# The expert mix from group 4 on as three products of rounded halves

## The diff under test

Groups 0 to 3 keep the full-precision mix. From group 4 on, x is split by ScalarE into a rounded half `x_hi` and by GpSimd into the remainder `x_lo`; the mixing matrices are split once, into `mix_w_hi` (ScalarE) and `mix_w_lo` (VectorE), and GpSimd places both halves of each 32x32 matrix, eight copies a group in place of four. `mix` is then three float32r matmuls for each of the four pieces of x: hi by hi, hi by lo, lo by hi. The new blocks are cleared by two more memsets of VectorE at the start.

```diff
-        blocks = sb("blocks", [P, BLOCK_BUFS, P])
+        mix_w_hi = sb("mix_w_hi", [P, NUM_COND, C], F32R)
+        mix_w_lo = sb("mix_w_lo", [P, NUM_COND, C], F32R)
+        blocks = sb("blocks", [P, EXACT_MIX, P])
+        blocks_hi = sb("blocks_hi", [P, BLOCK_BUFS, P], F32R)
+        blocks_lo = sb("blocks_lo", [P, BLOCK_BUFS, P], F32R)
+        x_hi = [sb(f"x_hi{i}", [P, T], F32R) for i in range(2)]
+        x_lo = [sb(f"x_lo{i}", [P, T], F32R) for i in range(2)]
...
-                if g >= BLOCK_BUFS:
+                if g == EXACT_MIX:
+                    pool.wait_ge(block_halves_zeroed, 1)
+                    pool.wait_ge(mix_w_hi_ready, 1)
+                    pool.wait_ge(mix_w_lo_ready, 1)
+                if g >= EXACT_MIX + BLOCK_BUFS:
                     pool.wait_ge(mixed, g - BLOCK_BUFS + 1)
                 for b in range(b0, BATCHES):
                     own = slice(b * C, (b + 1) * C)
-                    last = nc.gpsimd.tensor_copy(blocks[own, g % BLOCK_BUFS, own],
-                                                 mix_w[own, bass.ds(picks[b], 1), :].rearrange("p a d -> p (a d)"))
+                    if g < EXACT_MIX:
+                        last = nc.gpsimd.tensor_copy(
+                            blocks[own, g, own], mix_w[own, bass.ds(picks[b], 1), :].rearrange("p a d -> p (a d)"))
+                    else:
+                        nc.gpsimd.tensor_copy(
+                            blocks_hi[own, g % BLOCK_BUFS, own],
+                            mix_w_hi[own, bass.ds(picks[b], 1), :].rearrange("p a d -> p (a d)"))
+                        last = nc.gpsimd.tensor_copy(
+                            blocks_lo[own, g % BLOCK_BUFS, own],
+                            mix_w_lo[own, bass.ds(picks[b], 1), :].rearrange("p a d -> p (a d)"))
                 last.then_inc(blocks_placed, 1)
+
+            def split_x(g):
+                n = g - EXACT_MIX
+                pool.wait_ge(blocks_placed, g + 1)
+                pool.wait_ge(x_hi_ready, n + 1)
+                if n > 1:
+                    pool.wait_ge(mixed, g - 1)
+                nc.gpsimd.tensor_tensor(x_lo[n % 2][:], x_all[:, g, :], x_hi[n % 2][:].bitcast(F32), ALU.subtract
+                                        ).then_inc(x_lo_ready, 1)
+                pool.wait_ge(x_lo_ready, n + 1)
...
-            for g in range(3, GROUPS):
+            place(3, 0)
+            for g in range(EXACT_MIX, GROUPS):
                 place(g, 0)
+                split_x(g)
...
+            def split_x(g):
+                n = g - EXACT_MIX
+                act.wait_ge(x_loaded[g], 16)
+                if n > 1:
+                    act.wait_ge(mixed, g - 1)
+                nc.scalar.copy(x_hi[n % 2][:], x_all[:, g, :]).then_inc(x_hi_ready, 1)
...
             turned_hi(0)
+            nc.scalar.copy(mix_w_hi[:], mix_w[:]).then_inc(mix_w_hi_ready, 1)
+            split_x(EXACT_MIX)
             for g in range(1, GROUPS):
                 gate_ratio(g)
                 if g + 2 < GROUPS:
                     mixed_hi(g + 2)
                 turned_hi(g)
+                if g + 4 < GROUPS:
+                    split_x(g + 4)
...
+            nc.vector.memset(blocks_hi[:].bitcast(F32), 0.0)
+            nc.vector.memset(blocks_lo[:].bitcast(F32), 0.0).then_inc(block_halves_zeroed, 1)
...
+            dve.wait_ge(mix_w_hi_ready, 1)
+            nc.vector.tensor_tensor(mix_w_lo[:], mix_w[:], mix_w_hi[:].bitcast(F32), ALU.subtract
+                                    ).then_inc(mix_w_lo_ready, 1)
...
             def mix(g):
-                pe.wait_ge(x_loaded[g], 16)
+                n = g - EXACT_MIX
+                if n < 0:
+                    pe.wait_ge(x_loaded[g], 16)
+                else:
+                    pe.wait_ge(x_lo_ready, n + 1)
                 pe.wait_ge(blocks_placed, g + 1)
                 if g == 0:
                     pe.wait_ge(first_placed, 1)
                 if g > 1:
                     pe.wait_ge(y_lo_ready, g - 1)
                 for k in range(TC):
-                    last = nc.tensor.matmul(yT_ps[g % 2][:, k, :], x_all[:, g, k * P:(k + 1) * P],
-                                            blocks[:, g % BLOCK_BUFS, :], start=True, stop=True)
+                    cols = slice(k * P, (k + 1) * P)
+                    if n < 0:
+                        last = nc.tensor.matmul(yT_ps[g % 2][:, k, :], x_all[:, g, cols], blocks[:, g, :],
+                                                start=True, stop=True)
+                        continue
+                    nc.tensor.matmul(yT_ps[g % 2][:, k, :], x_hi[n % 2][:, cols], blocks_hi[:, g % BLOCK_BUFS, :],
+                                     start=True, stop=False)
+                    nc.tensor.matmul(yT_ps[g % 2][:, k, :], x_hi[n % 2][:, cols], blocks_lo[:, g % BLOCK_BUFS, :],
+                                     start=False, stop=False)
+                    last = nc.tensor.matmul(yT_ps[g % 2][:, k, :], x_lo[n % 2][:, cols],
+                                            blocks_hi[:, g % BLOCK_BUFS, :], start=False, stop=True)
                 last.then_inc(mixed, 1)
```

More of the change, by code:

```diff
@@ L19 @@
 Y_BUFS = 3
+EXACT_MIX = 4
 def mixed_lora_ffn(nc, x, condition, mix_weights, base_wT, hl_wT, lora_b, out):
@@ L95, in mixed_lora_ffn @@
         blocks_zeroed = sem("blocks_zeroed")
+        block_halves_zeroed = sem("block_halves_zeroed")
+        mix_w_hi_ready = sem("mix_w_hi_ready")
+        mix_w_lo_ready = sem("mix_w_lo_ready")
+        x_hi_ready = sem("x_hi_ready")
+        x_lo_ready = sem("x_lo_ready")
         cond_loaded = sem("cond_loaded")
```

## The program it belongs to

```python
# x (64, 32, 512); condition (64,) in 0..15; weights (16, 32, 32)
W = weights[condition]
y = jnp.einsum('bct,bcd->bdt', x, W)          # the mix
xf = y.reshape(B * S, 512)                    # 2048 rows
base = xf @ base_W.T                          # 512 x 512
logits = xf @ gate_W.T                        # 28 experts
top_vals, top_idx = jax.lax.top_k(logits, 2)
top_probs = jax.nn.softmax(top_vals)
gate_full = zeros((2048, 28)).at[rows, top_idx].add(top_probs)
h = jnp.einsum('nd,erd->ner', xf, lora_A)     # rank 8 for each expert
h = h * (gate_full * 2)[:, :, None]
out = x + base + jnp.einsum('ner,eor->no', h, lora_B)
```

## The kernel as it stood

| what | value |
|---|---|
| time, median of 3 | 119.25 us (119.03 to 120.0) |
| profiled execution, its own time | 119.06 us |
| its span in the profile | 117.3 us |
| TensorE matmul busy | 112.4 us (96%) |
| TensorE weight load busy | 96.9 us (83%) |
| VectorE busy | 61.1 us (52%) |
| ScalarE busy | 27.5 us (23%) |
| GpSimd busy | 18.3 us (16%) |
| chain that ended last, TensorE's share | 86% |
| of it, the mix | 10% |
| granted TensorE clock | 1.0 of full speed |

### Its profile

How to read it: one execution, slowest core, us unless ns; L and a number is a source line. 1 busy time by engine, 2 the same in 40 slices (tenths; PEclk the granted TensorE clock), 3 DMA queues, 4 the chain that set the end, 5 groups by cost and what they waited for, 6 DMA issues and landing times.

```text
span 117.3 us, 2039 instructions
## 1 busy us (share of the span) xinstructions
PE 112.4 (96%) x666; PEld 96.9 (83%) x666; DVE 61.1 (52%) x202; ACT 27.5 (23%) x72; POOL 18.3 (16%) x72
## 2 busy tenths in 40 slices
PE   5999699999999999999999999999999999999990
PEld 2688398989898898989889898989889898988890
DVE  2175782644728263653827264562926274473641
ACT  4079430212112040212103030212204021211110
POOL 3517783202001020202002020200000000000000
PEclk9999999999999999999999999999999999999999
DMA  2999999302002020201102020200202020100204
GB/s 97 316 343 347 308 386 386 126 0 78 14 0 89 6 89 0 89 0 41 57 0 89 0 89 0 89 3 10 85 0 89 0 89 6 73 16 0 89 29 150
DMA packets 6267, 10.79 MB, mean 92 GB/s; under 512 B 658, under 2 KB 1426, under 8 KB 6258
## 3 DMA queue, kind: packets, MB, share of 16 engines
q1 hardware_dynamic: 6256, 10.68, 26.1%
q10 hardware_dynamic: 2, 0.00, 0.0%
HBM read 6.48 MB, written 4.19 MB: 91 GB/s over the span
## 4 chain that ended last, share of the span: by engine, by line
PE 86%; DMA 5%; SPq 3%; DVE 2%; ACT 1%; issue 1%; DVEq 0%
PE out_ps L432 12%; PE out_ps L422 12%; PE out_ps L424 12%; PE yT_ps L394 10%; PE out_ps L453 6%; PE out_ps L457 6%; PE out_ps L455 6%; PE hl_ps L406 6%; PE hl_ps L409 6%; PE hl_ps L413 6%; DMA base_w<-base_wT 5%; PE gT_ps L443 3%; SPq L163 1%; SPq L146 1%; SPq L150 1%
## 5 line engine op out<-in xcount | busy, mean ns | idle before, releaser
L422 PE MATMUL out_ps<-base_w_hi,y_hi 128*128 128x512 f32 (+1 forms) x68 | 25.8, 383 | 0.0
L424 PE MATMUL out_ps<-base_w_hi,y_lo 128*128 128x512 f32 (+1 forms) x68 | 25.5, 379 | 0.0
L324 DVE TENSOR_TENSOR result<-out_ps,x_all 128x512 f32<-128x512 f32 x15 | 10.4, 691 | 28.8 <-PE out_ps L457 28.8
L190 POOL COPY blocks<-mix_w 32x32 f32 x62 | 14.2, 230 | 53.7 <-PE yT_ps L394 48.6
L224 ACT CAST y_hi<-yT_ps 128x512 fp32r<-128x512 f32 x16 | 9.4, 586 | 53.4 <-PE yT_ps L394 53.4
L394 PEld LDWEIGHTS yT_ps<-blocks,x_all 128*128 128x128 f32 x128 | 17.4, 200 | 2.1 <-DMA x_all<-x 0.9
L432 PE MATMUL out_ps<-base_w_lo,y_hi 128*128 128x512 f32 (+1 forms) x68 | 18.1, 382 | 0.9 <-DVE base_w_lo L343 0.8
L394 PE MATMUL yT_ps<-blocks,x_all 128*128 128x128 f32 x128 | 17.8, 284 | 0.2 <-DMA x_all<-x 0.2
L276 DVE TENSOR_TENSOR y_lo<-yT_ps,y_hi 128x512 fp32r<-128x512 f32 x16 | 11.0, 690 | 10.7 <-ACT y_hi L224 10.7
L432 PEld LDWEIGHTS out_ps<-base_w_lo,y_hi 128*128 128x128 f32 x68 | 12.3, 188 | 4.1 <-DVE base_w_lo L343 1.2
L422 PEld LDWEIGHTS out_ps<-base_w_hi,y_hi 128*128 128x128 f32 x68 | 12.8, 188 | 2.2 <-ACT base_w_hi L250 0.4
(11 more groups left out here) (39 smaller groups left out, 97.3 us busy)
## 6 DMA issues: line engine op xcount, KB each, us to landing
x_all<-x SPq DMA_DIRECT2D x16, 256.0 KB, 7.6
out<-result SPq DMA_DIRECT2D x15, 256.0 KB, 2.0
base_w<-base_wT SPq DMA_DIRECT2D x4, 256.0 KB, 5.4
hl_w<-hl_wT SPq DMA_DIRECT2D x2, 252.0 KB, 4.4
lb<-lora_b SPq DMA_DIRECT2D x1, 448.0 KB, 7.7
mix_w<-mix_weights SPq DMA_DIRECT2D x1, 256.0 KB, 2.7
out<-result SPq DMA_DIRECT2D x2, 128.0 KB, 1.7
cond<-condition ACTq DMA_DIRECT2D x1, 0.2 KB
```

The lines of the kernel that those rows point to most:

```text
L190: last = nc.gpsimd.tensor_copy(blocks[own, g % BLOCK_BUFS, own], mix_w[own, bass.ds(picks[b], 1), :].rearrange("p a d -> p (a d)"))
L422: nc.tensor.matmul(out_ps[bank][:, cols], y_hi[i][:, k, :], base_w_hi[:, k, cols], start=(k == 0), stop=False)
L424: nc.tensor.matmul(out_ps[bank][:, cols], y_lo[i][:, k, :], base_w_hi[:, k, cols], start=False, stop=False)
```

## On the chip

Change in run time: +4.8%.

The changed kernel took 125.22 us (median of 4, 123.93 to 125.72) against 119.34 us before (median of 4, 119.03 to 120.0): a ratio of 1.0484, 95% interval 1.0436 to 1.0532. It is slower by 4.8%. The profiled execution took 125.72 us, its span is 123.9 us.

A forecast was written before the change was run, and what follows sets the result against it. TensorE, busy throughout the steady state, was taken to bound the kernel. Twelve weight loads a mix add 0.44 to 0.51 us in each of twelve groups, 5.3 to 6.1 us in all, giving 125.0 us, range 123.4 to 126.3.

The forecast's parts named there:

- TensorE bounds the steady state: In seven steady microseconds TensorE is busy for all seven, VectorE for 3.5, ScalarE 1.3 and GpSimd 0.8.
- the cast, the copies and the subtraction fit beside it: Other engines' new work per group fits beside TensorE, if the subtraction takes less than about 4 us a group.
- the one-off splits: Splitting done once falls into idle time of ScalarE and VectorE; nothing was added for it.
- the weight load is a floor of 0.111 to 0.117 us under each pair: In the mix, a 128-column load takes at least 0.111 to 0.117 us, not shrinking with the moving columns.
- twelve such pairs cost 1.33 to 1.40 us a mix: Twelve loads set the mix's time: 0.44 to 0.51 us more a group, 5.3 to 6.1 us over twelve groups.
- nothing else would be added: Only the mix's 5.3 to 6.1 us were added; nothing for the one-off splits.
- Its middle: The central forecast for the whole kernel: 125.0 us, in a range of 123.4 to 126.3.
- The way to the other side: Mix loads hide entirely behind matmuls: 0.14 us saved twelve times, 117.6 us; faster by over 1% had chance 0.12.
- the 0.75 of that sum: Twelve 128-column matmuls of a mix at column speed, about 0.06 us each, put at 0.75 us.

The follow-up runs named there:

- second set: The changed kernel run again without edit, on another chip beside the kernel before: 124.48 us (median of 6), a ratio of 1.044.

## Review

### Why the prediction was right, and where its sum was off

The prediction was 125.0 us; 125.22 were measured, and 124.48 in a second set.

The main cause: after the change every 128-column piece of x is loaded into TensorE three times a mix instead of twice, and with rounded halves each load of 128 stationary columns holds TensorE for 0.11 us, however few columns are moved through it. A pair of load and full-precision matmul had taken as long. Twelve pairs took 1.29 us where eight had taken 0.89, the period of a group went from 6.667 to 7.096 us, and twelve groups make the 5.1 us by which the last result came later. With the third product alone left out, and all the splitting kept, the kernel took 119.0 us, as before the change (119.25). With the moving columns of each matmul halved and the pairs doubled, the pairs stayed 0.11 us apart and the kernel took 142.12 us. With the stationary columns halved (half of the mixed rows not computed, and so half the output partitions of each product not written) and as many instructions as in the changed kernel, the pairs stood 0.06 us apart and the kernel took 118.3 us.

By the Trainium skill, "TensorE: Matmul & The Clock Gate", section "LDWEIGHTS (loading the stationary operand)", a load takes about P/1.2 ns, where P is the number of stationary columns: 107 ns for 128 and 53 ns for 64. By that rule, the traces agree: 0.112 us between pairs with 128 stationary columns and 0.06 us with 64, though the latter is also near what 128 moving columns would take at the pace of a 512-column matmul (0.23/4 = 0.057 us), so that case does not tell which of the two limits it. The same page, section "Weight-path perf modes — Fast Weight Load (FWL) and DoubleRow", has a faster load switched on only for 128 weights of a type other than FP32. In these traces a load of 128 columns took 191 to 192 ns with float32r data and 191 ns with full float32, so rounding to float32r did not bring a faster one.

Point by point:

- That TensorE bounds the steady state, and that the cast, the copies and the subtraction fit beside it: right. GpSimd's subtraction took 1.29 us each, under the 4 us allowed, and the kernel with the split work but eight pairs was not slower than before.
- That the one-off splits fall into idle time: right. TensorE's last wait, on VectorE's share of the base weights, ended at 14.16 us against 14.18 before, and after it TensorE waited for no other engine.
- That the weight load is a floor of 0.111 to 0.117 us under each pair: borne out, at its low end, 0.112 us. The trace of the kernel before, from which it was taken, did not show it, and there was luck in that. The 0.111 us were read off full-precision pairs, and those take 0.11 us even where the load is hidden; the pairs of 252 moving columns, 0.117 us each, do not tell columns from load either. Only the edits of the changed kernel separate them.
- That twelve such pairs cost 1.33 to 1.40 us a mix, 0.44 to 0.51 us more, 5.3 to 6.1 us in all: somewhat too large. The first load of each mix hides behind the 512-column matmul ahead of it, so a mix costs 1.29 us, 0.40 more than before; the step a group was 0.43 us, with 0.03 us in the pieces behind the mix, and the sum 5.1 us.
- That nothing else would be added: not quite. The time behind the last result was 3.7 and 3.0 us in the two profiles of the changed kernel, each of them the slowest execution of its set, and 2.2 us before and in the three edited kernels. From before to after, 5.9 us of median difference in the first set and 5.3 in the second stand against the 5.1 of the steady state. The rest varies between executions. In both long ends a transfer of the instruction queue of about 1.5 us fell among the last stores, which landed late, and in none of the 2.2 us ends; no run tested whether it is the cause, which stays open. It isn't the length of the program as such: the kernel with half the stationary columns has the same 2280 instructions, and its span ended 115.9 - 113.72 = 2.2 us after its last result, and the one with twice the pairs has 2568 and ended 2.2 us after its own.

So it is in part luck that the forecast landed within 0.3 us. Its middle put the mix at about 5.7 us, 0.6 more than the 5.1 measured, and it left out the end, which made up for that.

The way to the other side, matmuls of 128 columns at column speed with their loads hidden, would have needed pairs 0.06 us apart. (Twelve of them are 0.72 us, not the 0.75 of that sum.) In these runs that pace appears only with half the stationary columns, where twelve pairs took 0.72 us, and in the first pair of a rounded mix.

### What to carry to other kernels

When a full-precision product is taken apart into passes of rounded halves, count the weight loads and not only the columns. With 128 moving columns, the full-precision product runs as two pairs of 0.111 us each, and three rounded passes are three pairs of the same 0.11 us, now set by their loads: half as much again, less what the work ahead hides. A rounded matmul of 128 columns is faster only where its load is hidden, 0.06 against 0.11 us. The load is hidden where enough columns move behind it; in this kernel the 512-column matmuls take 0.23 us and cover it. That suggests letting the wide operand move and keeping the reused one stationary, which no run here tried.

### What the runs showed that was not expected

- With 128 stationary columns, rounded pairs of 64 and of 128 moving columns both stood 0.11 us apart.
- Only the first load of a mix is free, behind the wide matmul ahead of it: that rounded pair took 0.06 us and each of the eleven behind it 0.11. In full precision the first pair took 0.11 us like the rest, so there the matmul itself is that slow.
- A 128x512 subtraction on GpSimd (1294 ns on average, twelve of them) left VectorE's own of the same size as it was: 691 ns after, 690 before.
